# Token lists in place of a scattered copy for the first experts, and a stage that normalises five tiles first

## The edit

`route_first` no longer scatters rows. VectorE writes marks of which tile of slots and which lane each token has; 25 small products on TensorE turn them into three lists over the 8 x 4 tiles of slots: row to read, row to write, and share (in three bf16 parts). The normalised rows are stored plainly to DRAM, and the weights of experts 0 and 1 and all biases are loaded during routing, on the same queue. `first_experts` gathers 125 rows per indirect DMA by the list, and treats and scatters its results one tile of 125 at a time. The share and token columns, the clearing of the slot buffer in `static_sums`, and the loads of slots are gone. `second_gnn` normalises tiles 0 to 4 and then 5 to 24, each as a batch with its own root and messages. A barrier is added after `first_experts`.

```diff
@@ static_sums
-        zero = sb("zero_s", [P, (4 * (D + 2), 5 * D)[i - 1]], F32) if i else None
+        zero = sb("zero_s", [P, 5 * D], F32) if i == 2 else None
...
-                    clear_rows(nc, pool, zero, (g.placed, g.results)[i - 1].rearrange("n d -> (n d)"), cleared, clear_out)
+                    clear_rows(nc, pool, zero, g.results.rearrange("n d -> (n d)"), cleared, clear_out)
@@ route_first (SLOTS = NE * CT = 32)
...
+                sp.dma_start(g.b1_rows1[:], g.L0_ffn_b1.rearrange("e (m i) -> (e m) i", i=128)).then_inc(ahead_in, 16)
+                for e in range(2):
+                    sp.dma_start(g.w1_first[:, e], g.L0_ffn_w1[e].rearrange("(f i) o -> i f o", i=128)).then_inc(ahead_in, 16)
+                    sp.dma_start(g.w2_first[:, e], g.L0_ffn_w2[e].rearrange("(m i) o -> i m o", i=128)).then_inc(ahead_in, 16)
+                sp.dma_start(g.b2_first[0:112], g.L0_ffn_b2[None, :, :].to_broadcast([112, NE, D])).then_inc(ahead_in, 16)
+                sp.dma_start(g.b2_first[112:P], g.L0_ffn_b2[None, :, :].to_broadcast([P - 112, NE, D])).then_inc(ahead_in, 16)
+                for m in range(T // 5):
+                    now = slice(m * 5, (m + 1) * 5)
+                    sp.wait_ge(rows_done, T + 5 * (m + 1))
+                    move(sp, g.xn.rearrange("(t p) d -> p t d", p=P)[:, now, :], xn[:, now, :], xn_out)
+                sp.wait_ge(xn_out, T // 5 * 32)
...
-                pool.wait_ge(places_ready, 1)
-                for t in range(T):
-                    pool.indirect_dma_start(
-                        out=g.placed, out_offset=bass.IndirectOffsetOnAxis(ap=scatter_at[:, t:t + 1], axis=0),
-                        in_=rows[:, t, :], in_offset=None, bounds_check=bound, oob_is_err=False).then_inc(scattered, 16)
-                pool.wait_ge(scattered, 16 * T)
...
+                pe.wait_ge(marked, 1)
+                for t in range(T):
+                    mm = nc.tensor.matmul(psum[0][0:P, 0:PARTS_OF * SLOTS], lane_hot[:, t, 0:P], tile_hot[:, :, t, :],
+                                          start=(t == 0), stop=(t == T - 1))
+                mm.then_inc(listed, 1)
...
+                step(V.tensor_tensor(hot_of(0), wide(tile, SLOTS),
+                                     in_pairs(number16[:]).to_broadcast([P, T, SLOTS // 2, 2]), ALU.is_equal))
+                step(V.tensor_tensor(hot_of(1), hot_of(0), wide(which, SLOTS), ALU.mult))
+                for k in range(3):
+                    step(V.tensor_tensor(hot_of(2 + k), hot_of(0), wide(shares[:, k], SLOTS), ALU.mult))
+                step(V.tensor_scalar(tile_hot[:, 0], tile_hot[:, 0], row_no[:, 0:1], None, ALU.mult))
+                V.tensor_tensor(lane_hot[:].rearrange("p n (h z) -> p n h z", z=2), wide(lane, C),
+                                in_pairs(g.iota[:P, 0:C]).to_broadcast([P, T, C // 2, 2]), ALU.is_equal).then_inc(marked, 1)
+
+                dve.wait_ge(listed, 1)
...
+                step(V.tensor_scalar(g.row_at1[:], token[:], -1.0, 0.0, ALU.add, ALU.max))
+                step(V.scalar_tensor_tensor(out=g.out_at1[:], in0=token[:], scalar=-1.0, in1=free[:], op0=ALU.add,
+                                            op1=ALU.add))
+                step(V.tensor_reduce(g.share_at1[:], got[:, 2:5].rearrange("p k i -> p i k"), AX.X, ALU.add))
@@ first_experts
-                    move(sp, rows[:, k], g.placed[e * CP:(e + 1) * CP, :].rearrange("(u p) d -> p u d", p=P), rows_in[k])
...
+                def gather(e):
+                    if e >= 2:
+                        pool.wait_ge(turned, F * (e - 1))
+                    for u in range(CT):
+                        n = e * CT + u
+                        pool.indirect_dma_start(
+                            out=rows[:, e % 2, u, :], out_offset=None, in_=g.xn,
+                            in_offset=bass.IndirectOffsetOnAxis(ap=g.row_at1[:, n:n + 1], axis=0), bounds_check=last,
+                            oob_is_err=False).then_inc(rows_in[e % 2], 16)
+
+                def scatter(e):
+                    for u in range(CT):
+                        n = e * CT + u
+                        pool.wait_ge(z_ready, n + 1)
+                        pool.indirect_dma_start(
+                            out=g.results, out_offset=bass.IndirectOffsetOnAxis(ap=g.out_at1[:, n:n + 1], axis=0),
+                            in_=z[:, e % 2, u, :], in_offset=None, bounds_check=last,
+                            oob_is_err=False).then_inc(y_out[e % 2], 16)
+
+                gather(0)
+                gather(1)
                 for e in range(NE):
...
+                    if e + 2 < NE:
+                        gather(e + 2)
+                    scatter(e)
...
+                    for u in range(CT):
+                        n = e * CT + u
+                        dve.wait_ge(out_done, n + 1)
+                        V.memset(z[:, k, u], 0.0).then_inc(dve_step, 1)
+                        step.count += 1
+                        V.tensor_tensor(y[:, u, :], p_out[n % 2][0:P, 0:D], b2[:, e, :], ALU.add).then_inc(out_read, 1)
+                        dve.wait_ge(out_read, n + 1)
+                        step(V.tensor_tensor(y[:, u, :], y[:, u, :], g.share_at1[:, n:n + 1].to_broadcast([P, D]), ALU.mult))
+                        V.tensor_tensor(mask[:, 0, u], y[:, u], y[:, u], ALU.is_equal).then_inc(dve_step, 1)
+                        V.tensor_scalar(mask[:, 1, u], y[:, u], LIMIT, None, ALU.is_gt).then_inc(dve_step, 1)
+                        V.tensor_scalar(mask[:, 2, u], y[:, u], -LIMIT, None, ALU.is_lt).then_inc(dve_step, 1)
+                        step.count += 3
+                        dve.wait_ge(dve_step, step.count)
+                        step(V.copy_predicated(z[:, k, u], mask[:, 0, u], y[:, u]))
+                        step(V.copy_predicated(z[:, k, u], mask[:, 1, u], high[:, 0]))
+                        V.copy_predicated(z[:, k, u], mask[:, 2, u], low[:, 0]).then_inc(z_ready, 1)
@@ second_gnn
+    BATCHES = [(0, 5), (5, T)]
...
+                for n, (lo, hi) in enumerate(BATCHES):
+                    act.wait_ge(var_ready, n + 1)
+                    A.activation(small[:, 3, lo:hi], small[:, 1, lo:hi], ACT.Sqrt).then_inc(root_done, 1)
+                for n, (lo, hi) in enumerate(BATCHES):
+                    act.wait_ge(scale_ready, n + 1)
+                    for t in range(lo, hi):
+                        A.activation(xn[:, t, :], g.xr[:, t, :], ACT.Identity, bias=small[:, 4, t:t + 1],
+                                     scale=small[:, 1, t:t + 1]).then_inc(xn_ready, 1)
...
+                for n, (lo, hi) in enumerate(BATCHES):
+                    for m in range(lo // FEW, hi // FEW):
...
+                    for t in range(lo, hi):
+                        V.tensor_scalar(msg[:, t, :], g.xr[:, t, :], small[:, 0, t:t + 1], small[:, 5, t:t + 1], ALU.subtract,
+                                        ALU.mult).then_inc(msg_ready, 1)
@@ program
+            route_first(nc, g, ahead_in)
+            first_experts(nc, g, ahead_in)
+            nc.clear_and_free_semaphores([ahead_in])
+            nc.all_engine_barrier()
```

More of the change, by code:

```diff
@@ L1016, in _ @@
             def _(pool):
-                if i:
-                    clear_rows(nc, pool, zero, (g.placed, g.results)[i - 1].rearrange("n d -> (n d)"), cleared, clear_out)
+                if i == 2:
+                    clear_rows(nc, pool, zero, g.results.rearrange("n d -> (n d)"), cleared, clear_out)
             @block.tensor
@@ L1457, with route_first @@
 F1 = 1024
+SLOTS = NE * CT
 LARGEST = 1e4
-def route_first(nc, g):
+def route_first(nc, g, ahead_in):
     with stage(nc) as (ctx, sem):
@@ L1465, in route_first @@
         ps = lambda n: ctx.enter_context(nc.psum_tensor(unique(n), [128, 512], F32))
-        rows, xT = sb("rows_r", [P, T, D + 2], F32), sb("xT_r", [128, F, N], F32)
-        xn = rows[:, :, 0:D]
+        xn, xT = sb("xn_r", [P, T, D], F32), sb("xT_r", [128, F, N], F32)
+        C, PARTS_OF = P + 1, 5
+        lane, tile = sb("lane_r", [P, T, 2], BF16), sb("tile_r", [P, T, 2], BF16)
+        lane_hot, tile_hot = sb("lane_hot_r", [P, T, C], BF16), sb("tile_hot_r", [P, PARTS_OF, T, SLOTS], BF16)
+        which, number16 = sb("which_r", [P, T, 2], BF16), sb("number16_r", [P, SLOTS], BF16)
+        shares, left = sb("shares_r", [P, 3, T, 2], BF16), sb("left_r", [P, T], F32)
+        row_no, free, token = sb("row_no_r", [P, 1], F32), sb("free_r", [P, SLOTS], F32), sb("token_r", [P, SLOTS], F32)
+        part, rest = sb("part_r", [P, T], F32), sb("rest_r", [P, T], F32)
         stats, small = sb("stats_r", [P, T, 6], F32), sb("small_r", [P, 4, T], F32)
@@ L1500, in _ @@
                                    pattern=[[1, P]], channel_multiplier=-1).then_inc(consts, 1)
-                pool.iota(rows[:, :, D + 1], pattern=[[P, T]], base=1, channel_multiplier=1,
+                pool.iota(number16[:], pattern=[[1, SLOTS]], base=0, channel_multiplier=0,
```

(134 more changed lines are left out.)

16 lines of the change are left out of this document (1 added, 15 removed).

## The program it belongs to

```
x = x + gnn0(layernorm(x))
# block 2: h = layernorm(x); T = 3125 tokens, E = 8, C = ceil(1.25 * T / E) = 489
probs = softmax(h @ gate_w + gate_b); idx = argmax(probs); prb = probs[idx]
pos = position of the token among those of its expert; kept = pos < C
buf[idx, pos] = h                        # tokens past C are dropped
hmid = relu(einsum('ecd,edf->ecf', buf, w1) + b1)      # d = 256, f = 1024
ybuf = einsum('ecf,efd->ecd', hmid, w2) + b2
x = x + nan_to_num(ybuf[idx, pos] * (prb * kept))
# block 3: h = layernorm(x); two rounds of  A^T @ (h @ W)  with a normalised 3125 x 3125 matrix A
x = x + relu(batchnorm(gcn(relu(gcn(h)))) + h)
x = x + ffn1(layernorm(x))
```

## The kernel as it stood

| | before |
|---|---|
| median of 3 runs | 2205.42 us |
| the profiled execution | 2204.2 us, span 2202.5 us |
| TensorE busy | 1735.7 us, 79% of the span |
| VectorE busy | 931.7 us, 42% |
| GpSimd busy | 342.5 us, 16% |
| 25 scatters of `route_first` (L1506) | start 830.45 to 866.47 us |
| loads of `first_experts` | issued from 873.21 us, DMA 221 GB/s from 873 to 896 |
| first rows of an expert turned and copied | 890.25 to 892.90 us |
| VectorE on the last expert's results (L1733 to L1748) | 1125.45 to 1134.53 us |
| last 4 scatters of `first_experts` (L1641) | 1134.83 to 1140.51 us |
| 0/1 marks of bf16 on VectorE (L723, 125x1008 and a smaller form) | 0.625 us mean |

### One profiled run, no edit

The page is one execution under the profiler, slowest core; times in us unless marked ns, Lnnn a source line. Parts: engine busy times, 40 slices in busy tenths (PEclk is TensorE's granted clock), DMA queues, the critical chain, the costliest instruction groups (busy, mean ns, idle before and its releaser), DMA issues. The chain is left out here.

```text
span 2202.5 us, 30930 instructions
## 1 busy us (share of the span) xinstructions
PE 1735.7 (79%) x10467; PEld 1238.4 (56%) x10467; DVE 931.7 (42%) x1970; ACT 487.9 (22%) x1117; POOL 342.5 (16%) x434
## 2 busy tenths in 40 slices
PE   3459999959886760799946999999999815699991
PEld 3459999949886560466622444555444315466660
DVE  8988999847652340244434000010100156333334
ACT  3127888801100110111112000000000011122220
POOL 0102333200000005011110000000100000355550
PEclk7569999959998865899977999999999955799995
DMA  3104444410215102433228553444655243122226
GB/s 91 37 26 128 138 138 141 139 23 1 77 55 100 33 1 74 136 107 108 61 53 218 146 151 86 113 123 112 179 148 146 55 137 98 33 57 60 57 53 175
DMA packets 128281, 209.94 MB, mean 95 GB/s; under 512 B 36043, under 2 KB 105023, under 8 KB 127794
## 3 DMA queue, kind: packets, MB, share of 16 engines
q1 hardware_dynamic: 95546, 176.43, 29.6%
q0 software_dynamic: 27376, 26.54, 4.3%
q10 hardware_dynamic: 5250, 5.54, 0.9%
HBM read 140.68 MB, written 70.75 MB: 96 GB/s over the span
## 5 line engine op out<-in xcount | busy, mean ns | idle before, releaser
L1944 PE MATMUL bank_w<-strips_w,room_w 125*128 125x500 f32 (+1 forms) x700 | 268.9, 546 | 22.1 <-DVE room_w L1998 20.1
L1944 PE MATMUL bank_w<-strips_w,later_w 125*128 125x500 f32 (+1 forms) x700 | 264.1, 539 | 3.2 <-DVE aggT_w L2005 1.6
L1944 PEld LDWEIGHTS bank_w<-strips_w,room_w 125*128 125x128 f32 x700 | 128.4, 193 | 164.7 <-issue 144.1
L1944 PEld LDWEIGHTS bank_w<-strips_w,later_w 125*128 125x128 f32 x700 | 126.3, 191 | 141.4 <-issue 139.5
L730 DVE TENSOR_TENSOR hot_b<-hot_b,marks 125x1512 bf16<-125x1512 bf16 (+1 forms) x175 | 151.0, 863 | 23.1 <-DVE hot_b L723 0.6
L823 PE MATMUL p_cw<-hot_b 125*125 125x252 bf16 x625 | 152.8, 280 | 8.8 <-ACT h L778 2.9
L826 PE MATMUL p_cw<-hot_b 125*125 125x126 bf16 x1250 | 151.7, 221 | 0.0
L826 PEld LDWEIGHTS p_cw<-hot_b 125*125 125x125 bf16 x1250 | 146.6, 140 | 0.0
L759 POOL COPY degs_now<-marks 125x16 bf16 (+3 forms) x175 | 89.6, 512 | 277.3 <-PE p_cw L826 197.8
L1027 PE MATMUL p_agg<-xparts,counts 125*125 125x192 bf16 x1250 | 111.1, 251 | 14.2 <-PEq L63 14.2
L1027 PEld LDWEIGHTS p_agg<-xparts,counts 125*125 125x125 bf16 x1250 | 109.4, 141 | 14.6 <-issue 14.6
(11 more groups left out here) (396 smaller groups left out, 2670.9 us busy)
## 6 DMA issues: line engine op xcount, KB each, us to landing
strips_w<-weights_dram SPq DMA_DIRECT2D x50, 875.0 KB
strips_w<-weights_dram SPq DMA_DIRECT2D x50, 492.2 KB
weights_dram<-h SPq DMA_DIRECT2D x100, 218.8 KB
w_f<-in_L_ffn_w_dram SPq DMA_DIRECT2D x16, 1024.0 KB
weights_dram<-h SPq DMA_DIRECT2D x75, 164.1 KB
w_all<-in_L_ffn_W_dram SPq DMA_DIRECT2D x16, 512.0 KB
y_u<-results_dram SPq DMA_DIRECT2D x10, 560.0 KB
strips_w<-weights_dram SPq DMA_DIRECT2D x50, 101.6 KB
```

The costliest lines, as they stand in the source:

```text
L1944: mm = nc.tensor.matmul(bank[2 * c + f][:, 0:k * P], rows[:, s, f * 128:(f + 1) * 128], strips[:, n % RING, lo:lo + k * P], start=(s == 0) ...
```

## Measured

New time over old: 0.9758, so faster.

The changed kernel takes 2149.78 us, the median of four runs (2148.94 to 2151.36), against 2203.54 us for the kernel before (four runs, 2199.48 to 2206.19): a ratio of 0.9758, with a 95% interval of 0.974 to 0.9777. It is 53.8 us faster; 2152 was predicted. The profiled execution has a span of 2149.6 us, against 2202.5.

A forecast was written before the change was run, and what follows sets the result against it. The prediction took TensorE to bound the loop over experts (227.8 us busy of 229) and summed savings in the waits around it, 38 + 10 + 5.5 = 53.5 us, to a forecast of 2152 us, range 2138 to 2168.

The forecast's parts named there:

- The sum for the wait ahead of the loop: From the last place to the first hidden product: 66.3 us would become 28, so 38 less.
- marks on VectorE: Between last place and first hidden product: about 7 us, six tiles of 800 or fewer elements and one of 3150.
- the small products: Between last place and first hidden product: 25 small products on TensorE at half clock, 5 us.
- The store of the normalised rows behind 5 MB of weights: During routing, on a shared queue: 8.2 MB at 221 GB/s takes 37 us, ending by 829, before the lists are done.
- The tail of the last expert: From the last output tile to the next stage: 20.8 us would become 10, so 10 less.
- The start of the second graph stage: From that stage to its first strip product, 29.5 us: messages free at about 1165, diagonal only at 1169.8; 5.5 us saved.
- all three waits: Before the expert loop, after it, and before the first strip product: savings of 38, 10 and 5.5 us, 53.5 together.
- The way to the slower side: In the expert loop: per-tile chain 2 us over 3.45 on 32 tiles returns 64 us, about 2216; slower had chance 0.02.

## Review

### Why the prediction was right

**What made the kernel faster.** TensorE was full in the loop over the experts before and after (228 of 229 us at a clock of 0.99), and the change shortened the waits around that loop. The largest part, 40.5 of 53 us, is the wait between the last token's place and the first product of expert 0, 66.3 us before and 25.8 after. Two things share it. With the token lists in place and the weights still loaded late, the wait was 39.7 us; with the weights loaded early and the rows still scattered tile by tile, it was 50.6. So the lists are worth 26.6 us of this wait and the early loads 15.8, each by itself.

**The sum for the wait ahead of the loop (38 us saved predicted, 40.5 measured).** The prediction counted what remains between the last place and the first product: marks on VectorE 7 us (6.7 measured, 830.70 to 837.4), 25 small products 5 (3.6), six short operations 1.3 (1.4), the barrier 2 (2.3 to the first gather), four gathers and their landing 9.7 (9.0), turning and copying 2.7 (2.8). The term that was most off is the small products: the clock was at half as forecast (0.50), but each took 0.14 us and not 0.2. The 7 us for the marks came out by luck. The price that the prediction named, 0.6 us per thousand elements on some 8 thousand, gives 4.8; the seven operations took 5.3, and six short ones ahead of them, which split a place into tile and lane and which the prediction didn't name, took 1.4.

**The store of the normalised rows behind 5 MB of weights.** The prediction put the end of this store at 829 us at the latest, at 221 GB/s, before the lists are done. It was done sooner: the DMA engines moved 333 GB/s from 793 to 798 us and were idle from 809 to 819 (share 0.00), so the store was not on the path.

**The tail of the last expert (10 us saved predicted, 9.9 measured).** From the last output product to the next stage, the VectorE work and the scatters of four tiles became those of one: 3.3 us of VectorE, one scatter, the landing and two barriers, 10.9 us in place of 20.8. With the results treated together again, it was 21.1 us.

**The start of the second graph stage (5.5 us saved predicted, 4.0 and 6.0 measured in two profiles).** The prediction said that with five tiles normalised first the messages (the normalised rows) would be early, but that the first strip's diagonal, which GpSimd adds to the strip, would then hold the product. So it was: the product waited for that diagonal, 25.5 us after the stage's start in one profile and 23.2 in another of the same kernel, against 29.5 before. With all 25 tiles normalised as one batch again it waited for the messages, 29.3 us. What sets the start now is the arrival of the strip: its loads are issued at 1105.2 us, behind the ten loads of the results on the same queue, which begin with the stage at 1096.4.

**The two later waits together.** With both undone (the results treated together, the 25 tiles as one batch) the kernel took 2162.97 us, and the changed kernel beside it 2147.41: 15.6 us, as the predicted 10 + 5.5. Undone singly, the tail and the batches moved the medians by 5.2 and 1.4 us only, over the 2149.78 us measured first for the changed kernel, and by 7.6 and 3.8 over the 2147.41 measured later. The changed kernel's own median differs by 2.4 us between the two occasions, so such small parts are read from the stage in the trace, or in one step large enough for the timing.

**The way to the slower side (2216 us).** It needed a chain of VectorE operations per result tile that is longer than the tile's 3.45 us of output products. It came close: the nine operations of a tile take 3.3 us, and VectorE 106 us in the loop, not the 96 predicted, since an operation on 256 columns costs more than a quarter of one on 1024 (0.45 us against 1.29 for the predicated copy). The loop stayed at 229.0 us. What a longer chain would have cost isn't shown: no run made it longer, and VectorE was free for more than half of the loop.

**What the prediction left out.** The routing stage up to the places became 3.4 us longer (51.9 to 55.4). The new operations on the shares are 0.35 of it. The other 3.1 lie ahead of the end of the gate's products, where TensorE's clock rose for some 5 us before (granted 0.84 in that window) and stayed at 0.50 after. With the early loads alone the stage took 55.1 us as well, and with the lists alone 52.2. So the early loads gave back about 3 us of what they took from the wait: without them the wait of the changed kernel was 13.9 us longer (39.7 against 25.8), but the kernel only 10.7 (2160.47 us against 2149.78).

**How far the total is luck.** The mechanism was right in all three waits, and they gave 54.4 us for the predicted 53.5. That the total fell as near as 53.8 is in part luck: the 3.4 us lost in the routing stage were nearly made up in the profiles by 2.8 us in the stages ahead of it, whose length varies by up to 3.8 us over the eight profiles kept.

### What to carry to other kernels

Where an engine is full in its loop, look at the waits ahead of the loop and behind it, and write each as a list of the steps that remain; such a list of rows came within 3 us on each wait here. A scatter whose indices come late can become a list that a gather reads: the store then runs while the indices are made, and only the first gathers stay on the path, four here in place of 25. Loads that the next stage needs belong ahead of the late indices, not beside the first gathers, which they slow down; but look at what they cost where they now run, here some 3 us of the stage ahead.

### What the runs showed of the hardware

**Gathers beside large loads.** With weights and biases loading from the same moment, the fourth gather took 16 us from its issue to its rows' use (848.4 to 864.3, DMA share 1.05 from 848 to 853); with the loads done earlier it took 4.3 (849.5 to 853.7, share 0.35), though the gathers are issued by GpSimd and the loads by SyncE. The Trainium skill says this in "DMA: Bandwidth & Descriptors", section "Issuing engines are not separate DMA queues": transfers of all issuing engines run on the same 16 engines and interleave there. The trace agrees, with these numbers.

**The end of a gather's row is not its landing.** The fourth gather's row ends at 850.76 and TensorE gets the rows at 853.74, 3.0 us later. The Trainium skill has it in "Perfetto Trace Analysis", section "DMA Instruction — SWDGE (GPSIMD)": the end that is reported is that of making the descriptors. The trace agrees in that the rows came after it; what the 3.0 us are spent on isn't shown.

**TensorE's clock in the gate.** Four windows in the same part of the gate's products (the third number from the end is the granted clock, then come DMA share and GB/s). The kernel before, and the changed kernel:

```profile
795.00:800.00 5.00, 5.00 (x42) 5.00 (x40) 4.15 (x13) 1.91 (x4) 0.00 (x0) 0.84 0.01 3
```

```profile
793.00:798.00 5.00, 5.00 (x26) 5.00 (x26) 2.90 (x9) 1.23 (x3) 0.00 (x0) 0.50 1.04 333
```

The lists without the early loads, and the early loads without the lists:

```profile
795.00:800.00 5.00, 5.00 (x40) 5.00 (x40) 2.97 (x10) 1.34 (x3) 0.00 (x0) 0.79 1.00 300
```

```profile
793.00:798.00 5.00, 5.00 (x27) 5.00 (x25) 3.93 (x12) 1.21 (x3) 0.00 (x0) 0.50 0.18 44
```

TensorE is busy throughout in all four. Without the early loads the clock rose toward the upper level (2.4 GHz), with them it stayed at the lower (1.2 GHz); the first 16 gate products took 1.81 us before the change and 3.37 after. In eight profiles it rose in the two kernels without the early loads and in none of the six with them. Taking the loads out of the changed kernel brought the rise back, and adding them to the kernel before took it away, so they are what the difference goes with. It doesn't go with the store of the normalised rows, which fills the DMA engines in the third window (share 1.00) while the clock is up. Each of the two kernels without the loads has one profile only, and by what way the loads act on the clock isn't shown. From 798 to 820 us TensorE is busy for 22.0 of 22 us in the changed kernel, and the granted clock there is 0.50.
